# Two Swin blocks as one pipeline, without copies of rows between them

## What was changed

Both blocks become one pipeline, `_swins`. Its 64 chunks are ordered by image: plain image 0, plain 1, shifted 0, plain 2, shifted 1, and so on, plain 7, shifted 6, shifted 7. The weights of both are loaded before the first chunk, in tiles of their own. A chunk's kind picks its weights, its bias and its number of norms. The plain block stores the wrapped rows a second time itself, the shifted one splits its last store at the bottom edge, and the two row copies are gone. Besides, in steps where chunk `a` is shifted and `b` is not plain, the maxima of the first quad, the values and the hidden layer with its gelu come later in the engines' order.

```diff
-def _swin(nc, keep, name, x_in, w, x_out, shifted):
+def _swins(nc, keep, x_in, w, x_mid, x_out):
...
-    LN = ["norm1"] if shifted else ["pe", "norm1"]
-    LA = len(LN)
+    LN = (("pe", "norm1"), ("norm1",))
+    NL = (2, 1)
...
-    NV = 4 if shifted else 1
-    NCHUNK = NI * NC
+    NV = (1, 4)
+    images = [(0, 0)] + [p for im in range(1, NI) for p in ((0, im), (1, im - 1))] + [(1, NI - 1)]
+    CHUNKS = [(s, im, c) for s, im in images for c in range(NC)]
+    NCHUNK = len(CHUNKS)
     NQUAD = NCHUNK * NQ
+    kind = lambda m: CHUNKS[m][0]
+    NORM = [sum(NL[kind(i)] for i in range(m)) for m in range(NCHUNK + 1)]
+    last_norm = lambda m: NORM[m + 1] - 1
...
+        both = lambda n, s: [sb(f"{n}{i}", s) for i in range(2)]
         x = sb("x", [128, NC, CH])
-        t = x if shifted else sb("t", [128, NC, CH])
-        cols = sb("cols", [128, len(COL)])
-        wqk = sb("wqk", [128, 2, 128])
-        wv = sb("wv", [128, C])
-        vb = sb("vb", [128, C])
-        wp = sb("wp", [128, 2, C])
-        w1 = sb("w1", [128, 128])
-        w2 = sb("w2", [128, C])
+        t = sb("t", [128, NC, CH])
+        cols = both("cols", [128, len(COL)])
...
+        kept = lambda m: x if kind(m) else t
+        loads = [(mean_w, "mean_w"), (half_w, "half_w"), (ident, "ident"), (hmask, "hmask"), (mask, "mask")]
...
+        for i in range(2):
+            loads += [(d[i], f"{n}_{i}") for d, n in ((cols, "cols"), (wqk, "wqk2"), (wv, "wv2"), (vb, "vb2"), (wp, "wp2"),
+                                                      (w1, "w12"), (w2, "w22"), (rel, "rel"))]
         NLOAD = 16 * len(loads)
-        XD = 4 if shifted else 2
-        CONSTS = 5 + 2 * NV
+        CONSTS = 5 + 2 * sum(NV)
...
+        def pieces(m, store):
+
+            s, im, c = CHUNKS[m]
+            for h in range(2):
+                r0 = c * 8 + h * 32 + (SHIFT if s else 0)
+                parts = [(r0, 0, 8)]
+                if store and s and r0 + 8 > HH:
+                    parts = [(r0, 0, HH - r0), (0, HH - r0, 8 - HH + r0)]
+                if store and not s and r0 == 0:
+                    parts.append((HH, 0, SHIFT))
+                for row, at, n in parts:
+                    for col0, to, width in ((SHIFT, 0, WW - SHIFT), (0, WW - SHIFT, SHIFT)) if s else ((0, 0, WW),):
+                        yield im, slice(64 * h, 64 * h + 64), row, at, n, col0, to, width
+
+        LOADED = [16 * sum(len(list(pieces(i, False))) for i in range(m % NC, m + 1, NC)) for m in range(NCHUNK)]
+        STORED = [16 * sum(len(list(pieces(i, True))) for i in range(m % 2, m + 1, 2)) for m in range(NCHUNK)]
+
+        def early(a, b):
+
+            return a is None or kind(a) == 0 or b is not None and kind(b) == 0
...
-            for c in range(NC):
-                load(0, c)
-            for im in range(NI):
-                for c in range(NC):
-                    if im < NI - 1:
-                        e.wait_ge(x2_done, im * NC + c + 1)
-                        load(im + 1, c)
-                    store(im, c)
-            for b in range(2):
...
+            def load(m):
+                s, im, c = CHUNKS[m]
+                if s and c == 0:
+                    last = CHUNKS.index((0, im, NC - 1))
+                    e.wait_ge(stored[last % 2], STORED[last])
+                    e.wait_ge(stored[(last - 1) % 2], STORED[last - 1])
+                src = x_mid if s else x_in
+                for im, r, row, at, n, col0, to, width in pieces(m, False):
+                    e.dma_start(x[r, m % NC].rearrange("p (r c) -> p r c", c=WW)[:, at:at + n, to:to + width],
+                                src[im, :, row:row + n, col0:col0 + width]).then_inc(x_loaded[m % NC], 16)
+
+            def store(m):
+                e.wait_ge(xo_done, m + 1)
+                dst = x_out if kind(m) else x_mid
+                for im, r, row, at, n, col0, to, width in pieces(m, True):
+                    e.dma_start(dst[im, :, row:row + n, col0:col0 + width],
+                                xo[r, m % 2].rearrange("p (r c) -> p r c", c=WW)[:, at:at + n, to:to + width])\
+                        .then_inc(stored[m % 2], 16)
+
+            for m in range(NC):
+                load(m)
+            for m in range(NCHUNK):
+                if m + NC < NCHUNK:
+                    e.wait_ge(x2_done, m + 1)
+                    load(m + NC)
+                store(m)
...
-                if u == 3 and has_c:
+                if u == 3 and has_c and early(a, b):
                     gelu(c)
                 if quad(n):
                     transposed(n)
+                if u == 3 and has_c and not early(a, b):
+                    gelu(c)
...
+            for i in range(2):
+                for a in range(NV[i]):
+                    for b in range(2):
+                        e.tensor_tensor(bias[i][:, a, b], rel[i][:], mask[:, a, b:b + 1].broadcast_to([128, NH, WT]), ALU.add)\
+                            .then_inc(const_done, 1)
...
                 if quad(n + 1):
                     add_bias(n + 1)
+                if quad(n + 1) and (u or early(a, b)):
                     maxima(n + 1)
                 if u == 0 and f is not None:
                     finished(f)
                 if u == 0 and quad(n - 1):
                     outputs(n - 1)
-                if u == 0 and has_a and LA == 2:
-                    normal(0, a * LA)
+                if u == 0 and not early(a, b) and quad(n + 1):
+                    maxima(n + 1)
...
-                if u == 3 and has_a:
+                    normal(0, last_norm(a))
+                if u == 3 and has_a and early(a, b):
                     values(a, 1)
                     values(a, 0)
                 if u and quad(n - 1):
                     outputs(n - 1)
+                if u == 3 and has_a and not early(a, b):
+                    values(a, 1)
+                    values(a, 0)
...
-                if u == 3 and has_a:
+                if u == 0 and has_a and kind(a) == 0:
+                    square_sums(0, NORM[a])
+                if u == 3 and has_a and early(a, b):
                     values(a)
-                if u == 3 and has_c:
+                if u == 3 and has_c and early(a, b):
                     hidden(c)
...
+                if u == 3 and has_c and not early(a, b):
+                    hidden(c)
+                if u == 3 and has_a and not early(a, b):
+                    values(a)
...
-def _copy_rows(nc, keep, name, rows_from, rows_to):
-
-    done = keep.enter_context(nc.semaphore(name))
-    with nc.Block() as block:
-        @block.sync
-        def _(e):
-            e.dma_start(rows_to, rows_from).then_inc(done, 16)
-            e.wait_ge(done, 16)
...
-    x3 = scratch("after_swin", (NI, C, HH + S, WW))
-    x4 = scratch("after_shifted_swin", (NI, C, HH + S, WW))
+    x3 = scratch("after_swin", (NI, C, HH + SHIFT, WW))
+    x4 = scratch("after_shifted_swin", (NI, C, HH, WW))
...
-        _swin(nc, keep, "w0", x2, {**wt, **{n: wt[n + "_0"] for n in SWIN_WEIGHTS}}, x3, False)
-        _copy_rows(nc, keep, "x3_rows", x3[:, :, 0:S], x3[:, :, HH:HH + S])
-        _swin(nc, keep, "w1", x3, {**wt, **{n: wt[n + "_1"] for n in SWIN_WEIGHTS}}, x4, True)
-        _copy_rows(nc, keep, "x4_rows", x4[:, :, HH:HH + S], x4[:, :, 0:S])
-        _adaptive_blur(nc, keep, x4[:, :, 0:HH].rearrange("i c h w -> i c (h w)"), wt, pixels(out))
+        _swins(nc, keep, x2, wt, x3, x4)
+        _adaptive_blur(nc, keep, pixels(x4), wt, pixels(out))
```

More of the change, by code:

```diff
@@ L840, in _swin @@
     OC = 2 * (HD + 1)
-    LN = ["norm1"] if shifted else ["pe", "norm1"]
-    LA = len(LN)
+    LN = (("pe", "norm1"), ("norm1",))
+    NL = (2, 1)
     COL = {n: i for i, n in enumerate(["pe_g", "pe_b", "norm1_g", "norm1_b", "norm2_g", "norm2_b",
                                        "q_b", "k_b", "proj_b", "fc1_b", "fc2_b"])}
-    NV = 4 if shifted else 1
-    NCHUNK = NI * NC
+    NV = (1, 4)
+    images = [(0, 0)] + [p for im in range(1, NI) for p in ((0, im), (1, im - 1))] + [(1, NI - 1)]
+    CHUNKS = [(s, im, c) for s, im in images for c in range(NC)]
+    NCHUNK = len(CHUNKS)
     NQUAD = NCHUNK * NQ
+    kind = lambda m: CHUNKS[m][0]
+    NORM = [sum(NL[kind(i)] for i in range(m)) for m in range(NCHUNK + 1)]
+    last_norm = lambda m: NORM[m + 1] - 1
     with ExitStack() as ctx:
-        sb = lambda n, s, d=F32: ctx.enter_context(nc.sbuf_tensor(f"{name}_{n}", s, d))
-        sem = lambda n: keep.enter_context(nc.semaphore(f"{name}_{n}"))
-        ps = lambda n, s: ctx.enter_context(nc.psum_tensor(f"{name}_{n}", s, F32))
+        sb = lambda n, s, d=F32: ctx.enter_context(nc.sbuf_tensor(f"w_{n}", s, d))
+        sem = lambda n: keep.enter_context(nc.semaphore(f"w_{n}"))
+        ps = lambda n, s: ctx.enter_context(nc.psum_tensor(f"w_{n}", s, F32))
+        both = lambda n, s: [sb(f"{n}{i}", s) for i in range(2)]
         x = sb("x", [128, NC, CH])
-        t = x if shifted else sb("t", [128, NC, CH])
-        cols = sb("cols", [128, len(COL)])
```

(135 more changed lines are left out.)

13 lines of the change are left out of this document (4 added, 9 removed).

## The computation

```python
def _block(x, H, W, shift, mask, ...):          # WS = 8, NH = 8, HD = 8, C = 64
    shortcut = x
    h = layernorm(x, n1g, n1b).reshape(B, H, W, Cc)
    if shift > 0:
        h = jnp.roll(h, (-shift, -shift), (1, 2))
    xw = windows(h)                              # 64 windows of 8 x 8 pixels
    q, k, v = heads(xw @ qw + qb)
    attn = softmax(einsum('bhnd,bhmd->bhnm', q * SCALE, k) + bias + mask)
    o = einsum('bhnm,bhmd->bhnd', attn, v) @ pw + pb
    if shift > 0:
        o = jnp.roll(o, (shift, shift), (1, 2))
    x = shortcut + o
    return x + (gelu(layernorm(x, n2g, n2b) @ f1w + f1b) @ f2w + f2b)

t = layernorm(t, pe_g, pe_b)
for i, shift in enumerate((0, 4)):
    t = _block(t, H, W, shift, mask if shift > 0 else None, ...)
```

## Where the time went without the edit

| | us |
|---|---|
| median of 3 runs | 6027.68 (6026.14 to 6030.83) |
| profiled execution: its own time | 6032.35 |
| profiled execution: span | 6030.5 |

### Profiler output for the unedited kernel

How to read it: one execution, slowest core, us unless ns; L and a number is a source line. 1 busy time by engine, 2 the same in 40 slices (tenths; PEclk the granted TensorE clock), 3 DMA queues, 4 the chain that set the end, 5 groups by cost and what they waited for, 6 DMA issues and landing times. The chain is left out here.

```text
span 6030.5 us, 106230 instructions
## 1 busy us (share of the span) xinstructions
PE 5538.2 (92%) x42656; PEld 2400.2 (40%) x42656; DVE 4284.8 (71%) x6781; ACT 3924.4 (65%) x4349; POOL 2599.6 (43%) x2260
## 2 busy tenths in 40 slices
PE   6999999999999977999999997999998799999566
PEld 2222222222222212222222223666665566666355
DVE  6666666666666637998999995777775566666477
ACT  4777777777777755777777774555654355555465
POOL 2565665666565651221111222555554455555000
PEclk9999999999999998999999998999998899999688
DMA  1110101011010002111111100000000111111243
GB/s 33 25 25 15 27 16 32 8 34 25 17 25 10 17 18 57 39 26 27 25 39 39 32 15 20 18 23 19 21 22 12 29 23 19 23 19 18 75 128 93
DMA packets 214411, 179.02 MB, mean 30 GB/s; under 512 B 175712, under 2 KB 178528, under 8 KB 204704
## 3 DMA queue, kind: packets, MB, share of 16 engines
q1 hardware_dynamic: 213920, 172.23, 12.9%
HBM read 112.78 MB, written 47.71 MB: 27 GB/s over the span
## 5 line engine op out<-in xcount | busy, mean ns | idle before, releaser
L214 POOL TENSOR_TENSOR a_sum_p<-a_sum_p,a_p 128x512 f32<-128x512 f32 x960 | 1232.9, 1284 | 732.4 <-ACT a_p L265 730.4
L265 ACT ACTIVATE a_p<-a_s_ps 128x1024 f32<-128x1024 f32 x1024 | 1044.3, 1020 | 435.2 <-PE a_s_ps L460 429.4
L714 DVE TENSOR_SCALAR_CACHE_REDUCE a_p<-a_s_ps 128x1024 f32<-128x1024 f32 x1024 | 1209.8, 1222 | 72.4 <-PE a_s_ps L778 47.3
L680 ACT ACTIVATE a_p<-a_p,a_nrow 128x4096 f32<-128x4096 f32 x256 | 949.7, 3710 | 412.7 <-DVE a_nrow L717 412.7
L473 PE MATMUL a_acc<-a_p,a_vt 128*64 128x512 f32 x4096 | 1104.9, 618 | 0.6 <-ACT a_accs L251 0.6
L790 PE MATMUL a_acc<-a_p,a_vs 128*64 128x512 f32 x4096 | 1001.5, 610 | 1.5 <-ACT a_res L687 0.7
L345 DVE TENSOR_SCALAR_CACHE_REDUCE a_srow<-a_s_ps 128x1024 f32<-128x1024 f32 x512 | 626.6, 1224 | 345.7 <-PE a_s_ps L448 345.7
L355 DVE TENSOR_REDUCE a_mparts<-a_s_ps 128x1 f32<-128x1024 f32 x512 | 626.4, 1223 | 239.5 <-PE a_s_ps L448 239.5
L987 POOL TENSOR_TENSOR w_p<-w_p,w_nmx 128x1024 f32<-128x1024 f32 x256 | 487.2, 1903 | 550.1 <-DVE w_nmx L1120 550.1
L448 PE MATMUL a_s_ps<-a_ks,a_qs 96*128 96x512 f16 x2048 | 627.3, 388 | 17.7 <-DMA a_ks<-a_hb 12.9
L642 POOL TENSOR_TENSOR a_rz<-a_z,a_minus_one 128x1 f32<-128x1 f32 x256 | 141.0, 551 | 1125.5 <-ACT a_p L680 1125.5
(11 more groups left out here) (167 smaller groups left out, 7351.9 us busy)
## 6 DMA issues: line engine op xcount, KB each, us to landing
bl_s<-bl_drow SPq DMA_DIRECT2D x8, 2048.0 KB, 7.1
a_xa<-x SPq DMA_DIRECT2D x8, 1024.0 KB, 7.5
a_xr<-x SPq DMA_DIRECT2D x16, 512.0 KB, 6.7
a_rden<-a_rrow SPq DMA_DIRECT2D x64, 128.0 KB, 2.9
after_attention<-a_res SPq DMA_DIRECT2D x64, 128.0 KB, 2.4
a_xa<-after_attention SPq DMA_DIRECT2D x8, 1024.0 KB, 7.6
a_xr<-after_attention SPq DMA_DIRECT2D x16, 512.0 KB, 8.5
a_qs<-a_packed SPq DMA_DIRECT2D x32, 256.0 KB, 4.6
```

The costliest lines, as they stand in the source:

```text
L214: e.tensor_tensor(sum_p[:, y], sum_p[:, y], p[:, kt % NP, CH:UQ], ALU.add).then_inc(addp_done, 1)
L265: e.activation(p[:, kt % NP], s_ps[:, slot_b(kt)].rearrange("p a n -> p (a n)"), ACT.Exp).then_inc(exp_done, 1)
L680: e.activation(p[:, s], p[:, s], ACT.Exp, bias=nrow[:, s:s + 1], accum_out=z[:, s:s + 1]).then_inc(exp_done, 1)
L714: e.tensor_scalar(p[:, s, c * PW:c * PW + PW], s_ps[:, c % 2].rearrange("p a n -> p (a n)"), 1.0, None, ALU.mult, ALU.max, accum_out=nm[:, ...
```

## Measured

Run time went down by 0.92%.

The changed kernel takes 5970.73 us (median of 4 runs, 5967.85 to 5978.86) against 6026.91 us before (4 runs, 6022.85 to 6030.83): a ratio of 0.9908, 95% interval 0.9897 to 0.992. The profiled execution has a span of 5967.8 us (before: 6030.5).

A forecast was written before the change was run, and what follows sets the result against it. TensorE was taken as nearest its limit in both blocks. 6028 - 75 (seam) - 4.5 (second copy) + 8 (start) gave 5956 us; some 13 us for the order of work led to 5944 us, range 5908 to 5972.

The forecast's parts named there:

- The seam's term: Between last plain and first shifted store: 102 us pass, one pipeline needs about 27.5, so 75 us go.
- The start: Ahead of the first matmul: eight more weight loads and eight more bias additions cost about 8 us.
- The term for the new order of work: Shifted chunks followed by shifted: later maxima, values, gelu win back TensorE idle time on 26 chunks, some 13 us.
- The step on the second copy: Ahead of the blur: dropping the row copy there saves about 4.5 us more.
- The strongest case against: Every change of chunk kind: TensorE starves, late gelu delays exponentials; 1.3 us more per chunk, about 6040 us; slower: 0.02.

## Looking back

### Why the prediction was right in direction and near the edge of its range

**The main cause is the overlap of the two blocks:** while the last plain chunks leave the pipeline, shifted ones already enter it. With everything of the change but the one pipeline (weights ahead, no copies, new stores, new order) the kernel took 6032.7 us, no less than before; with one pipeline it took 5980.8 us when all plain chunks go first, and 5970.7 us in the changed order. The distance from the last plain result to the first shifted one, the seam, fell from 102.3 us before, by way of 87.4 us without copy and weights, to 26.9 us in one pipeline with all plain chunks first. The seam was not empty: TensorE was busy for 64.3 of the 102.3 us, at a mean granted clock of 0.72 (it stood at half speed, 1.2 GHz, for part of the stretch), against 1.00 (2.4 GHz) in the 26.9 us. How much of the gain is idle time and how much is the clock, no run separates, and the prediction did not ask. Removing copies and weight loads from the seam bought 15 us there, and only some 9 to 11 us of the whole, with the output tensor kept at 68 rows (6020.1 us, 0.9985 of before).

**The seam's term was right in mechanism, and its size partly by luck.** The prediction read 102 us between the last plain and the first shifted store, less one period, as 75 us. First to last result shrank by 74.3 us. Part of that reading was too large: while the plain block drained, its last two results came 25.9 and 23.3 us apart instead of 28.0, which was 6.7 us already gained in the kernel before. On the other side the changed kernel has fewer drops of TensorE's granted clock (0.99 from 3840 to 5500 us, where the shifted block before had 0.98). In the traces of the other three kernels with one pipeline the same distance shrank by 61.5 us (all plain chunks first), 63.9 us (old order of work) and 80.7 us (68 rows), so a match within 1 us is chance.

**The start was sized right.** Eight more weight loads and eight more bias additions were put at 8 us. The first matmul came 8.7 us later after the first weight load. The first result came 4.7 us later in the changed kernel's trace, but 7.0 to 8.8 us later in the traces of the five other kernels with the same start (111.1 to 112.9 us against 104.1). The granted clock goes with it: from 3750 to 3800 us it was 0.99 in the changed kernel, 0.84 to 0.90 in the five others and 0.91 before.

**The term for the new order of work failed.** The prediction let later maxima, values and gelu win back a third of TensorE's extra idle time on 26 shifted chunks (25 in the order as it is written), 13 us. The step got no shorter: with the old order in the merged pipeline a shifted step took 26.84 us, with the new one 26.86 us, and the kernel 5975.6 against 5970.7 us, which the runs cannot tell apart. TensorE's waits for the transposed softmax, the attention's output and the norm shrank from 2.3 to 1.1 us, and new ones of 1.3 us for gelu and the softmax itself took their place. Idle time of the busiest engine was taken for a reserve that order could release, though the step's length was 26.8 us either way. The kernel before had the same step of 26.84 us wherever the granted clock was 1.00, with TensorE busy for 24.4 of it, as in the changed kernel. Its mean of 27.1 us came from pairs of steps in which the clock fell (0.97 on the mean, 55.1 us instead of 53.7), a term that the prediction did not have.

**The step on the second copy failed too, in sign.** Dropping the copy ahead of the blur should have saved 4.5 us; instead the blur's first load came 3.7 us later after the last result. The cause is not the copy but a size that the diff changed in passing: without the four spare rows, the output tensor has its channels 16,384 bytes apart instead of 17,408. The last store then took 8.6 us to land instead of 2.3. With only the 68 rows put back the wait was 1.3 us and the kernel took 5956.0 us, 14.8 us less; its blur began 3.6 us sooner after the last result than before the change, so the term itself was near its 4.5 us. The prediction had no term for the layout at all. In the traces 7.3 us of it are the wait at the end. Another 6.4 us lie between the first and the last result, where ScalarE and GpSimd have stalls of 1.3 to 2.9 us, 22 us of idle time that the kernel with 68 rows does not have; how a stall comes about is not shown.

So 5944 us became 5970.7: of the 27 us too few, about 15 are the tensor's layout and 13 the order of work. That 5970.7 us still lies inside the range, which ended at 5972, is owed to the range's width and not to a term for the layout. With the layout put back the time is 5956.0 us, and the prediction's sum stood at 5956 us before its guess on the order; that they meet is partly luck too, since the parts differ (80.7 us for the seam and not 75, 3.6 us for the copy and not 4.5) and the runs of that kernel lie 7 us apart. The strongest case against, that mixing chunks of unequal length starves TensorE, did not show: all plain chunks first, then all shifted ones, was not faster (5980.8 us).

Not settled: whether the mix itself saves anything over one kind after the other (5970.7 against 5980.8 us, with runs that overlap and that are longer where the mean granted clock is lower), and whether the blur's 2.5 us longer run belongs to the tensor's layout (408.6 to 408.8 us in three kernels with 64 rows, 406.0 in a fourth, 405.8 to 406.3 us in three with 68).

### What to carry to other kernels

Where two stages of the same shape follow one another, price the seam from the last result of one to the first result of the next, and subtract what the drain already runs faster; joining the pipelines bought far more than clearing the seam of copies and loads. An engine's idle time in a steady step is no reserve until the order that would use it shortens the step: measure the step, not the wait. When a change drops a tensor's spare rows, look at the distance between its channels and at how long its stores take to land, even where nothing waits for them.

### What the runs showed of the hardware

Stores of 240 and 16 bytes to a tensor with channels 16,384 bytes apart landed late, and in two classes. Worked out from the landings that the trace records, it took in the changed kernel, from the end of a chunk's last issue to its last landing, 4.0 to 5.9 us where image plus chunk number is odd and 8.4 to 12.1 us where it is even, 16 chunks each without an exception. The three other kernels with 64 rows have the same two classes, 3.0 to 5.9 and 8.0 to 12.3 us. At 17,408 bytes apart the same stores landed within 1.3 to 3.0 us, and in the kernel before within 1.5 to 3.4 us. The two classes follow the address, not the time, so the layout in memory decides. Only these two distances were tried, and what in the memory makes the stores late stays open. The Trainium skill, "DMA: Bandwidth & Descriptors", section "Latency and other measured facts", has copies slow down at row pitches that are large powers of two (2 MiB and up) and advises padding the pitch by a few KiB. By that row alone a pitch of 16 KiB would not have looked slow, since its copies at 512 KiB still ran at 207 GB/s against 214 with padding; these small stores were late at 16 KiB, and 1 KiB of padding was enough.

Beside the slow stores the engines' loads of instructions were slower too. The longest one of 16 KiB took 4.57 us in the changed kernel and 3.65 to 3.90 us in the three others with 64 rows, against 1.48 to 1.50 us in the three with 68. ScalarE and GpSimd stood idle with nothing to wait for, each of the eleven times from a moment between the first issue and the last landing of a shifted chunk's stores, ten times of a chunk in the late class. That a late load of instructions is what stopped them fits seven of the eleven and is not shown. The Trainium skill, "Runtime: NRT & Kernel Launch", section "Instruction fetch mechanics", has each sequencer fetch its next 16 KiB by a DMA queue of its own and calls the cost mostly hidden. In the kernels with 68 rows the trace agrees that it is hidden, with no such idle time; beside the slow stores, if the loads are the cause, it was not.
